# A gather and segment kernel in rounds of 25 tiles instead of 15, with two tiles of each round copied as columns

## The edit

A round has 25 tiles in five batches (129 rounds in each layer, the number of tiles stays 3,225), and two tiles of each round are copied as columns: the last of the third and of the fifth batch. GpSimd gathers the other 23. ScalarE copies 32 columns in each of the five batches, VectorE 24, 24, 16, 16 and 16, the same in all three layers; the third batch's 32 columns of ScalarE are in two pieces of 16, each with its own index load. All edge rings have five slots instead of three. To make room, the one-hot tensors lie where the destination numbers were, and two buffers of the node phases lie in the edge rings. Left out below is where the same new arguments are handed on.

```diff
@@ -39,7 +39,7 @@
 SB = 5
-RING = 3
+RING = 5
 T = -(-E // (P * SB * RING)) * SB * RING
 ITERS = T // (SB * RING)
 BATCHES = ITERS * RING
@@ -47,14 +47,12 @@
 ZERO_ROW = P * T
-MAX_REGS = 32
-ACT_COLS = [[(0, 32), (32, 64), (64, 96)], [(0, 32), (32, 60), (60, 88)], [(0, 32), (32, 60), (60, 88)]]
-DVE_COLS = [[(96, 108), (108, 120), (120, 128)], [(88, 104), (104, 116), (116, 128)],
-            [(88, 104), (104, 116), (116, 128)]]
+ACT_COLS = [[(0, 0, 32)], [(0, 32, 64)], [(0, 64, 80), (1, 0, 16)], [(1, 16, 48)], [(1, 48, 80)]]
+DVE_COLS = [[(0, 80, 104)], [(0, 104, 128)], [(1, 80, 96)], [(1, 96, 112)], [(1, 112, 128)]]
 HEAD, TAIL = 3, 2
 PAIRS = (ITERS - HEAD - TAIL) // 2
-COL_R, COL_C = RING - 1, SB - 1
-POOL_TILES = [SB - (r == COL_R) for r in range(RING)]
+HELPED, COL_C = (2, 4), SB - 1
+POOL_TILES = [SB - (r in HELPED) for r in range(RING)]
 NT = -(-N // P)
@@ -121,17 +119,21 @@
         rows_ring = sb("rows_ring", [P, RING, SB, D])
         state_ring = sb("state_ring", [P, RING, SB, D])
         attr_ring = sb("attr_ring", [DE0, RING, SB * P])
-        lo_hot = sb("lo_hot", [P, RING, SB, P], BF16)
-        hi_hot = sb("hi_hot", [P, RING, SB, HI], BF16)
+        hot_words = RING * SB * P // 2
+        lo_hot = dst_sb[:, 0:hot_words].bitcast(BF16).rearrange("p (r c l) -> p r c l", r=RING, l=P)
+        hi_hot = dst_sb[:, hot_words:hot_words + RING * SB * HI // 2].bitcast(BF16).rearrange(
+            "p (r c h) -> p r c h", r=RING, h=HI)
         hid_ring = sb("hid_ring", [D + 1, RING, SB * P])
-        idx_row = sb("idx_row", [1, P], I32)
-        col_rows = sb("col_rows", [D, 2, P])
+        idx_row = sb("idx_row", [1, len(HELPED), P], I32)
+        col_rows = sb("col_rows", [D, 2, len(HELPED), P])
         row_ring = sb("row_ring", [P, NRING, NB], I32)
-        agg = sb("agg", [P, NRING, NB, D])
+        agg = rows_ring[:, :, :, :].rearrange("p r c d -> p (r c) d")[:, 0:NRING * NB, :].rearrange(
+            "p (q c) d -> p q c d", q=NRING)
         act_t = sb("act_t", [P, NRING, NB, D])
-        feat = sb("feat", [P, NRING, NB, D])
+        feat = state_ring[:, :, :, :].rearrange("p r c d -> p (r c) d")[:, 0:NRING * NB, :].rearrange(
+            "p (q c) d -> p q c d", q=NRING)
         feat_all = sb("feat_all", [D + 2, NPAD])
         store = sb("store", [P, NRING, NB, D])
         stats = sb("stats", [P, NB, 6])
@@ -168,11 +170,11 @@
         bank = [ctx.enter_context(nc.psum_tensor(f"bank{k}", [P, 512], F32)) for k in range(8)]
         term = bank[0:RING]
-        hid_ps = bank[3:5]
+        hid_ps = bank[5:7]
         count_ps = bank[7]
         iota_ps = bank[6][:, P:2 * P]
         tail_ps, shift_ps, whole_ps, before_ps = bank[3], bank[4], bank[5], bank[6]
-        turned_ps = bank[5]
+        turned_ps = bank[7][:, 0:D]
         tr_ps = bank[0:2]
         msg_ps = bank[2:4]
         root_ps = [bank[4:6], bank[6:8]]
@@ -330,19 +332,11 @@
             return feat_cols[0:rows, bass.ds((i * NRING + q) * NB + c, n), :]
-        def load_columns(kind, begin, end):
+        def load_columns(kind, h, begin, end):
             return nc.values_load_multi_w_load_instructions(
-                idx_row[0:1, begin:end], engines=[kind], min_val=0, max_val=N - 1,
+                idx_row[0:1, h, begin:end], engines=[kind], min_val=0, max_val=N - 1,
                 skip_runtime_bounds_check_because="src holds node numbers")[1]
-        def copy_columns(kind, copy, side, begin, end):
-            for first in range(begin, end, MAX_REGS):
-                stop = min(first + MAX_REGS, end)
-                for lane, col in zip(range(first, stop), load_columns(kind, first, stop)):
-                    last = copy(col_rows[:, side, lane:lane + 1], feat_all[0:D, bass.ds(col, 1)])
-            return last
         def node_cols(i, q):
@@ -403,10 +397,11 @@
                 sp.dma_start(attr_ring[0:width, r, :], attr[:, bass.ds(b * (SB * P), SB * P)]
                              ).then_inc(attr_loaded[r], 16)
-            def load_idx(i, begin, end, loaded):
-                lanes = src[begin:end, bass.ds(i * (RING * SB) + (COL_R * SB + COL_C), 1)]
-                with nc.allow_non_contiguous_dma("one index of each lane"):
-                    sp.dma_start(idx_row[0:1, begin:end], lanes.rearrange("p o -> o p")).then_inc(loaded, 16)
+            def load_idx(i, pieces, loaded):
+                for h, begin, end in pieces:
+                    lanes = src[begin:end, bass.ds(i * (RING * SB) + (HELPED[h] * SB + COL_C), 1)]
+                    with nc.allow_non_contiguous_dma("one index of each lane"):
+                        sp.dma_start(idx_row[0:1, h, begin:end], lanes.rearrange("p o -> o p")).then_inc(loaded, 16)
             def first_loads(k):
...
@@ -655,12 +650,13 @@
                     pe.wait_ge(gathered[k][r], (i + 1) * 16 * POOL_TILES[r])
                     cols = POOL_TILES[r] * D
                     last = nc.tensor.matmul(term[r][:, 0:cols], ident[:, :], flat(rows_ring[:, r, 0:POOL_TILES[r], :]),
-                                            start=False, stop=r != COL_R)
-                    if r == COL_R:
-                        pe.wait_ge(act_copied[k], (i + 1) * RING)
+                                            start=False, stop=r not in HELPED)
+                    if r in HELPED:
+                        pe.wait_ge(act_copied[k], i * RING + r + 1)
                         pe.wait_ge(dve_copied[k], (i + 1) * RING)
-                        last = nc.tensor.matmul(term[r][:, COL_C * D:COL_C * D + D], col_rows[:, side, :],
+                        last = nc.tensor.matmul(term[r][:, COL_C * D:COL_C * D + D],
+                                                col_rows[:, side, HELPED.index(r), :],
                                                 MSG_W[k][:, :], start=False, stop=True)
                     last.then_inc(term_ready[k], 1)
@@ -704,11 +700,15 @@
                     if not first:
                         pe.wait_ge(combined[k], (i - 1) * RING + r + 1)
-                    if r == COL_R:
-                        pe.wait_ge(act_copied[k], (i + 1) * RING)
+                    if r in HELPED:
+                        pe.wait_ge(act_copied[k], i * RING + r + 1)
                         pe.wait_ge(dve_copied[k], (i + 1) * RING)
-                        nc.tensor.transpose(turned_ps[:, 0:D], col_rows[:, side, :], ident[0:D, 0:D])
+                        h = HELPED.index(r)
+                        if not (first and h == 0):
+                            pe.wait_ge(cols_kept, i * len(HELPED) + h)
+                        nc.tensor.transpose(turned_ps, col_rows[:, side, h, :], ident[0:D, 0:D])
                     for c in range(SB):
                         last = nc.tensor.matmul(term[r][:, c * D:c * D + D],
                                                 hid_ring[:, r, c * P:c * P + P], wt["w3_e"][:, :],
@@ -854,13 +854,18 @@
                                                  hid_ps[1][0:D, 0:(SB - HALF) * P], ACT.Relu,
                                                  bias=b3_sb[:, 0:1]).then_inc(hid_ready, 1)
-                        act.wait_ge(act_idx_loaded[r], (k * ITERS + i + 1) * 16)
+                        pieces = ACT_COLS[r]
+                        act.wait_ge(act_idx_loaded[r], (k * ITERS + i + 1) * 16 * len(pieces))
                         if not early:
-                            act.wait_ge(term_ready[k], (i - 2) * RING + COL_R + 1)
+                            act.wait_ge(term_ready[k], (i - 2) * RING + HELPED[-1] + 1)
                         act.sem_inc(act_turn, 1)
-                        copy_columns(mybir.EngineType.Activation, nc.scalar.copy, side, *ACT_COLS[k][r]
-                                     ).then_inc(act_copied[k], 1)
+                        for h, begin, end in pieces:
+                            for lane, col in zip(range(begin, end),
+                                                 load_columns(mybir.EngineType.Activation, h, begin, end)):
+                                last = nc.scalar.copy(col_rows[:, side, h, lane:lane + 1],
+                                                      feat_all[0:D, bass.ds(col, 1)])
+                        last.then_inc(act_copied[k], 1)
                 act.wait_ge(feat_t_ready[k], NBATCHES)
                 sided_loop(act, body)
@@ -1037,17 +1042,18 @@
                 def load_lanes(i, r, early):
-                    dve.wait_ge(dve_idx_loaded[r], (k * ITERS + i + 1) * 16)
+                    pieces = DVE_COLS[r]
+                    dve.wait_ge(dve_idx_loaded[r], (k * ITERS + i + 1) * 16 * len(pieces))
                     if not early:
-                        dve.wait_ge(term_ready[k], (i - 2) * RING + COL_R + 1)
+                        dve.wait_ge(term_ready[k], (i - 2) * RING + HELPED[-1] + 1)
                     dve.sem_inc(dve_turn, 1)
-                    begin, end = DVE_COLS[k][r]
-                    return list(zip(range(begin, end), load_columns(mybir.EngineType.DVE, begin, end)))
```

(23 more changed lines are left out.)

## The program it belongs to

```python
def conv(x, src, dst, edge_attr, W_msg, W_edge, W_root, b):   # layers 1 and 2, edge_attr: 32 wide
    msg = x[src] @ W_msg + edge_attr @ W_edge
    agg = segment_max(msg, dst)                                # 0 where a node has no edge
    return leaky_relu(agg + x @ W_root + b)

def weighted(x, src, dst, edge_attr, ...):                     # layer 3, edge_attr: 17 wide
    w = relu(edge_attr @ W1.T + b1) @ W2.T + b2
    agg = segment_sum(w * x[src], dst)
    return relu(x @ Ws.T + bs + agg @ Wn.T + bn)

h = relu(layernorm(x)); x = x + conv(conv(h))
h = relu(layernorm(x)); x = x + weighted(h)
```

## The kernel as it stood

| what | value |
|---|---|
| time, median of 3 runs | 11893.91 us (11893.78 to 11894.84) |
| profiled execution | 11894.18 us |
| its span | 11892.5 us |
| TensorE matmul busy | 9481.5 us (80%) |
| GpSimd busy | 8860.1 us (75%) |
| VectorE busy | 6735.7 us (57%) |
| ScalarE busy | 6456.9 us (54%) |
| granted TensorE clock | 1.00 of full speed |

### One profiled run, no edit

The page is one execution under the profiler, slowest core; times in us unless marked ns, Lnnn a source line. Parts: engine busy times, 40 slices in busy tenths (PEclk is TensorE's granted clock), DMA queues, the critical chain, the costliest instruction groups (busy, mean ns, idle before and its releaser), DMA issues.

```text
span 11892.5 us, 340627 instructions
## 1 busy us (share of the span) xinstructions
PE 9481.5 (80%) x30390; PEld 6636.1 (56%) x30390; DVE 6735.7 (57%) x36733; ACT 6456.9 (54%) x60010; POOL 8860.1 (75%) x9339
## 2 busy tenths in 40 slices
PE   7888888888888777777777777768888888888887
PEld 6666666666666655555555555545555555555556
DVE  7666666666666355555454545555555555555553
ACT  5555555555555344444444444446666666666664
POOL 5777777777777677777777777767777777777776
DMA  3333333333333333333333333323333333333333
GB/s 100 97 97 97 97 97 97 97 97 97 97 97 97 77 97 97 97 97 97 97 97 97 97 97 97 97 76 91 91 91 90 91 91 91 91 90 91 91 91 78
DMA packets 1088331, 1115.82 MB, mean 94 GB/s; under 512 B 629190, under 2 KB 876968, under 8 KB 1086434
## 3 DMA queue, kind: packets, MB, share of 16 engines
q0 software_dynamic: 298560, 459.19, 19.2%
q1 hardware_dynamic: 788018, 642.99, 17.2%
q10 hardware_dynamic: 112, 0.04, 0.0%
HBM read 606.03 MB, written 495.01 MB: 93 GB/s over the span
## 4 chain that ended last, share of the span: by engine, by line
POOL 44%; issue 29%; DMA 14%; DVE 6%; PE 3%; SPq 3%; DVEq 2%; POOLq 1%; ACT 0%; ACTq 0%
POOL rows_ring L505 42%; DMA rows_ring<-table,src_ring 9%; DMA src_ring<-in_src 4%; DVE col_rows L1050 3%; PE bank L657 2%; POOL agg L540 2%; DVE state_ring L1098 2%; SPq L409 1%; SPq L448 1%; DVEq L1098 1%; DVEq L1092 0%; DVEq L1050 0%; POOLq L274 0%; PE bank L663 0%; DVE rows_ring L1076 0%
## 5 line engine op out<-in xcount | busy, mean ns | idle before, releaser
L505 POOL DMA_INDIRECT rows_ring<-table,src_ring x9030 | 8556.6, 948 | 2888.2 <-issue 2546.1
L344 ACT COPY col_rows<-feat_all 96x1 f32 x58480 | 5703.2, 187 | 4487.1 <-issue 3642.4
L1050 DVE COPY col_rows<-feat_all 96x1 f32 x24080 | 2794.2, 145 | 2472.1 <-PE bank L657 1824.2
L657 PE MATMUL bank<-rows_ring,ident 128*128 128x480 f32 (+1 forms) x2580 | 2401.0, 1034 | 1572.7 <-DMA rows_ring<-table,src_ring 1567.1
L650 PEld LDWEIGHTS bank<-w_edge_sb,attr_ring 32*128 32x128 f32 x12900 | 2843.4, 324 | 739.9 <-issue 635.5
L650 PE MATMUL bank<-w_edge_sb,attr_ring 32*128 32x96 f32 x12900 | 3154.2, 427 | 11.9 <-DMA attr_ring<-in_ea 10.5
L1098 DVE SCALAR_TENSOR_TENSOR state_ring<-state_ring,keep,bank 128x96 f32<-128x96 f32 x6450 | 2027.4, 314 | 619.2 <-issue 51.4
L695 PE MATMUL bank<-attr_ring,w_h_sb 18*96 18x512 f32 x1290 | 1297.4, 1107 | 645.6 <-DMA attr_ring<-in_ea 638.5
L657 PEld LDWEIGHTS bank<-rows_ring,ident 128*128 128x128 f32 x2580 | 646.5, 311 | 1883.5 <-DMA rows_ring<-table,src_ring 1880.2
L713 PE MATMUL bank<-w_e_sb,hid_ring 97*128 97x96 f32 x6450 | 1556.2, 428 | 0.0
L713 PEld LDWEIGHTS bank<-w_e_sb,hid_ring 97*128 97x128 f32 x6450 | 1445.5, 332 | 119.4 <-issue 117.4
(11 more groups left out here) (108 smaller groups left out, 2163.6 us busy)
## 6 DMA issues: line engine op xcount, KB each, us to landing
running<-state_ring SPq DMA_DIRECT2D x1935, 240.0 KB
rows_ring<-table,src_ring POOLq DMA_INDIRECT x9030
attr_ring<-in_ea SPq DMA_DIRECT2D x1290, 80.0 KB
src_ring<-in_src SPq DMA_DIRECT2D x1935, 2.5 KB
attr_ring<-in_ea SPq DMA_DIRECT2D x645, 45.0 KB
idx_row<-in_src SPq DMA_DIRECT2D x1290, 0.0 KB
idx_row<-in_src SPq DMA_DIRECT2D x1075, 0.1 KB
idx_row<-in_src SPq DMA_DIRECT2D x860, 0.1 KB
```

Source lines behind the costliest of these rows:

```text
L344: last = copy(col_rows[:, side, lane:lane + 1], feat_all[0:D, bass.ds(col, 1)])
L505: pool.indirect_dma_start(rows_ring[:, r, c, :], None, table[k][:, :], bass.IndirectOffsetOnAxis(ap=src_ring[:, r, c:c + 1], axis=0),).the ...
L657: last = nc.tensor.matmul(term[r][:, 0:cols], ident[:, :], flat(rows_ring[:, r, 0:POOL_TILES[r], :]), start=False, stop=r != COL_R)
L1050: last = v.tensor_copy(col_rows[:, side, lane:lane + 1], feat_all[0:D, bass.ds(col, 1)])
```

## On the chip

The edit cost 5.8% of the run time.

The kernel takes 12588.11 us (median of 4 runs, 12584.41 to 12591.99) against 11893.85 us before (4 runs): 1.0584 times the time, 95% interval 1.0565 to 1.0602, 694 us slower. The profiled execution took 12590.44 us, its span is 12588.7 us.

A forecast was written before the change was run, and what follows sets the result against it. It took GpSimd to bound all three edge layers: 129 gathers fewer at 1.25 us save 161 us from 11893.85, less some 30 us taken off for VectorE in the first layer, giving 11,760 us, range 11,715 to 11,880.

The forecast's parts named there:

- 129 gathers fewer are worth 161 us: All three edge layers: GpSimd issues 129 gathers fewer at 1.25 us each, 161 us in all.
- ScalarE can keep up: ScalarE with 32 columns per batch: 5.1 us in the first layer, about 5.6 in the third, fitting barely under 5.75.
- VectorE's sum: First layer, per batch: 3.17 + 0.86 + 1.39 = 5.42 us, plus 1.2 us of index loads, mostly hidden; 5.6 to 5.9 remain.
- most of them to hide behind the one-hots: First layer: most of VectorE's 1.2 us of index loads per batch overlap its one-hots.
- VectorE tight in the first layer only: VectorE called the tight engine in the first layer, 5.6 to 5.9 us a batch, at the edge of 5.75.
- the full gain: Second and third layer: batches at GpSimd's pace, 5.75 us instead of 5.83.
- The rival that it named: First layer: half of VectorE's index loads stay visible, 6.05 us a batch, 190 us lost, 11,925 us; slower overall had 0.12.
- 5.42 us of copies, scan and one-hots: VectorE's first-layer batch without index loads, at 19.2 columns on average: 3.17 + 0.86 + 1.39 us.
- the deeper rings and the shared buffers cost nothing: Edge layers: deeper rings only loosen waits GpSimd does not feel; shared buffers add no order on the path.
- a copied column at 0.12 us: VectorE in the first layer: each copied column costs 0.12 us.

## Afterwards

### Why the prediction was wrong

The prediction was 11,760 us (11,715 to 11,880); measured were 12588.11. The main cause is that VectorE, not GpSimd, sets the pace of the kernel after, in all three layers: 6.45, 5.99 and 6.23 us per batch instead of 5.75, and what lifts it is the time in which it loads its 16 or 24 source numbers into registers, together with a standstill of 2.9 us at each jump back of its loop. With loads of one number instead of 16 or 24, and as many copies with an address computation each, the kernel took 11766.87 us, 821 us less.

- That 129 gathers fewer are worth 161 us was right. With VectorE's register loads left out and its copies made from fixed places the kernel took 11728.07 us, 168 us less than the kernel before.
- That ScalarE can keep up was right in the first two layers, where everything ran at 5.75 us as soon as VectorE was relieved, and not quite in the third, for which the prediction gave it 5.6 us a batch. With half of VectorE's columns ScalarE set the pace there, at 5.90 us: 5.66 for its work and 0.25 for its own standstill of 2.47 us at the end of every loop turn of ten batches, a term that the prediction had for neither engine. Why the third layer took 5.78 us where VectorE loaded nothing, and 5.83 with its loads cut to one number, was not isolated.
- The step that failed is VectorE's sum, in three terms. First, it expected "most of them to hide behind the one-hots" in the first layer, and its 5.6 to 5.9 us left 0.2 to 0.5 us of a load visible. Of a load of 16 numbers 0.47 us stayed visible, of one of 24 1.18 us, on average 0.75 us. No row stood behind that expectation, and the kernel before could not have shown it: VectorE waited for TensorE there anyway (197.4 us for the row products alone in 1000 us of that layer).
- Second, it named VectorE tight in the first layer only. In the second no one-hots run ahead of the load, and 1.17 us for 16 numbers and about 2 to 2.3 for 24 come on top of copies and scan (2.29 us of idle time before a batch with 24, 1.99 before another). Batches of 4.83 and 6.96 us make (3 x 4.83 + 2 x 6.96) / 5 = 5.68 us, with 0.29 for the loop jump 5.97; 5.99 were measured. In the third VectorE stood idle for 1.87 us of each batch of 6.23, all of it loads, jumps and other time without a named wait. The prediction had given these layers the full gain.
- Third, the jump at the end of a loop turn was in no term. VectorE stands still for about 2.9 us in every ten batches. In the kernel before it waited for TensorE or the gathers and had time to lose that in; in the kernel after it is 0.29 us of every batch. With four rounds per turn instead of two the kernel took 12314.13 us, 274 us less.
- The rival that it named, half of the loads visible in the first layer, for 11,925 us, was the right mechanism in too small a size: visible were 0.75 us there instead of 0.6, and the jump adds 0.29. The prediction's own 5.42 us of copies, scan and one-hots and these two make 6.46 us a batch; 6.45 were measured. The other two layers it left out.
- That the deeper rings and the shared buffers cost nothing was right. With them, and one copied tile per round instead of two, the kernel took 12202.75 us; 24 gathers in 25 tiles at 1.25 us come to 12,215 by the sum.

Between the 5.42 us that the prediction summed for VectorE and the 5.75 us of a batch lay 0.33 us, and loads and jumps had to fit into it. The other terms held: it had a copied column at 0.12 us with its address computation, and 0.117 were measured. Busy time does not show what was missing: in the kernel after VectorE set the pace of the first two layers and was busy for 76% and 60% of 1000 us in each.

### What to carry to other kernels

Moving work off the bounding engine pays only up to the pace of the engine that takes it over, and here each gather saved (1.25 us) put 128 columns on two engines. For the taker, count its queue's work too: register loads, address computations and loop jumps show as idle time "issue", and are free only as long as the engine waits for others. An overlap seen on an engine that is waiting anyway is no proof that it holds when the engine is full; look for a stretch where it runs back to back.

### What the runs showed of the hardware

- A register load is one instruction whose length grows with the count: on VectorE 0.30 us for one number, 0.60 for 8, 0.85 for 12, 1.10 for 16 in the second layer and 1.35 in the first, and 1.6 to 2.1 for 24. A register-addressed copy of a 96x1 column costs it 0.117 us, of which 0.046 is the address computation; with a fixed address it is 0.065.
- VectorE lost 2.9 us at each jump back of a loop of two rounds, and in 2000 to 3000 us no other standstill of that length is in its timeline. With four rounds per turn a standstill was as long, and there were half as many. ScalarE lost 2.47 us at a jump back in the third layer of the kernel with half of VectorE's columns.
- The granted TensorE clock of 0.50 cost this kernel nothing. Ten products with 32x96 take 2.44 us and two with 128x480 take 1.97 us in the kernel after both in the first layer (1.00) and in the second (0.50). The kernel before was also executed with a mean clock of 0.663, at 11895.86 and 11897.23 us, among executions at 1.00 that took 11894.38 to 11896.92 us. What TensorE did before the clock fell was no less work than elsewhere, 36.4 us busy in the 40 us up to 4240 us and 17.7 in the 20 us after; the clock fell at 4260 us, as the last batches gave way to the short node phase. The Trainium skill, "TensorE: Matmul & The Clock Gate", section "Seeing it yourself", warns that clock events in a trace can be unreliable. The equal durations fit that, or a kernel whose float32 products wait for something other than the clock; no run here tells the two apart.
